# Neighbour maximum of a two-layer graph network: pooling ahead of counting, count work in the layer ends, tile-wise layer ends, last two groups stored wide

### What is the reference?

```python
def _sage_pool_layer(x, src, dst, Wp, bp, Ws, Wn, b):
    h_pool = relu(x @ Wp.T + bp)
    agg = segment_max(take(h_pool, src, axis=0), dst, num_segments=N)
    deg = segment_sum(ones, dst, num_segments=N)
    h_neigh = where(deg[:, None] > 0, agg, 0)
    return x @ Ws.T + h_neigh @ Wn.T + b

h = relu(_sage_pool_layer(x, src, dst, ...layer 1))
x = layernorm(x + _sage_pool_layer(h, src, dst, ...layer 2))   # first block
x = layernorm(x + segment_sum(x[dst], src))                     # second block
# third block: three attention layers over the edges (they use log(count))
# fourth block: three layers of a mixture of experts (they use count / degree)
```

### What does the change do?

- `adjacency` turns x and computes the pooled features of the first layer (with the bias as a matmul of one row) before the counting loop; ScalarE applies the ReLU and VectorE makes the second part.
- Degrees come out of the counting matmuls themselves, through a column of ones; the turning of the counts, their copy, and the place of each node's last edge leave `adjacency`. The places are made on TensorE at the start of `sage` and on VectorE at its second group.
- Floor, mask and logarithm of the counts move from GpSimd to VectorE and ScalarE behind the last group of the first layer; the turned counts too; their scaling by the degree moves from `propagate` to the end of the second layer.
- The gathered rows are no longer multiplied by a mask: a node without edges gathers a row of zeros.
- What follows the gather (turn, copy, weights, ReLU, pooling of the second layer, splitting; or residual and layer norm) goes tile by tile instead of over all five tiles at once. The product of each node's own features is computed ahead of the gather.
- Each group's store is cut in two transfers (112 and 13 partitions); the last two groups are laid out so that each partition writes five rows that lie together.

The core of the diff:

```diff
@@ adjacency, TensorE @@
+                pe.wait_ge(g.x_loaded, 16)
+                for t in range(T):
+                    last = nc.tensor.transpose(g.wide(0)[:, t * P:(t + 1) * P], g.xa[:, t, :], g.ident[0:P, 0:P])
+                last.then_inc(x_turned, 1)
+                pe.wait_ge(g.sage_loaded, 16 * 12)
+                pe.wait_ge(x_t_ready, 1)
+                for t in range(T):
+                    to = psum[0:P, 2 * 512 + t * D:2 * 512 + (t + 1) * D]
+                    nc.tensor.matmul(to, g.x_t[:, 0, t * P:(t + 1) * P], g.w_sage[:, 0, :], start=True, stop=False)
+                    last = nc.tensor.matmul(to, g.ones[0:1, 0:P], g.b_pool[0:1, 0, :], start=False, stop=True)
+                last.then_inc(pooled, 1)
+                clear((0, 1))
+                pe.wait_ge(pool_ready, 1)
+                clear((2, 3))
...
-                for s in range(T):
-                    for d in range(T):
-                        to = row_main(s)[:, d * P:(d + 1) * P] if d < 4 else row_rest(s)
-                        last = nc.tensor.transpose(to, g.count_t[:, d, s * P:(s + 1) * P], g.ident[0:P, 0:P])
-                last.then_inc(turned, 1)
@@ sage, TensorE, behind the last group @@
-                    pe.wait_ge(agg_masked, layer + 1)
+                    pe.wait_ge(rows_copied, base + GROUPS)
+                    if layer == 0:
+                        turn_counts()
+                    else:
+                        spread_degree()
                     for t in range(T):
-                        last = nc.tensor.transpose(g.wide(0)[:, t * P:(t + 1) * P], agg_n[:, t, :], g.ident[0:P, 0:P])
-                    last.then_inc(agg_turned, 1)
+                        add_self(layer, t)
+                    if layer:
+                        pe.wait_ge(count_scaled, 1)
+                    for t in range(T + 1):
+                        if t < T:
+                            pe.wait_ge(agg_fetched[t], 16 * (layer + 1))
+                            if t >= 3:
+                                pe.wait_ge(agg_ready, T * layer + t - 2)
+                            nc.tensor.transpose(agg_turned_at(t), agg_n[:, t, :], g.ident[0:P, 0:P]).then_inc(agg_turned, 1)
+                        if t:
+                            add_neighbours(layer, t - 1)
@@ sage, stores @@
-                        sp.dma_start(max_rows[:, ds(group, 1), :, :].rearrange("p o j f -> p (o j) f"), rows[:, n % 2, :, :]).then_inc(rows_stored[n % 2], 16)
+                        for lo, hi in ((0, SPRAY), (SPRAY, P)):
+                            if side_by_side(group):
+                                sp.dma_start(wide_rows[ds(group, 1), lo:hi, :].rearrange("o p f -> (o p) f"),
+                                             rows[lo:hi, n % 2, :, :].rearrange("p j f -> p (j f)")).then_inc(rows_stored[n % 2], 16)
+                            else:
+                                sp.dma_start(max_rows[ds(group, 1), lo:hi, :, :].rearrange("o p j f -> (o p) j f"),
+                                             rows[lo:hi, n % 2, :, :]).then_inc(rows_stored[n % 2], 16)
@@ sage, GpSimd @@
-                pool.tensor_copy(g.log_count[:, :, :], g.count_t[:, :, :]).then_inc(self_added, 1)
...
-                pool.tensor_scalar(far[:, :, :], g.log_count[:, :, :], 0.0, -BIG, ALU.is_le, ALU.mult).then_inc(far_ready, 1)
-                pool.wait_ge(far_ready, 1)
-                pool.tensor_scalar(g.log_count[:, :, :], g.log_count[:, :, :], 1.0, None, ALU.max).then_inc(count_floored, 1)
@@ sage, VectorE @@
+                def floor_counts():
+                    chain.link(nc.vector.tensor_copy(g.log_count[:, :, :], g.count_t[:, :, :]))
+                    for t in range(T):
+                        block_t = g.log_count[:, t, t * P:(t + 1) * P]
+                        last = nc.vector.tensor_tensor(block_t, block_t, g.ident[0:P, 0:P], ALU.add)
+                    chain.link(last)
+                    chain.link(nc.vector.tensor_scalar(far[:, :, :], g.log_count[:, :, :], 0.0, -BIG, ALU.is_le, ALU.mult))
+                    nc.vector.tensor_scalar(g.log_count[:, :, :], g.log_count[:, :, :], 1.0, None, ALU.max).then_inc(count_floored, 1)
...
+                def scale_counts():
+                    dve.wait_ge(degree_spread, 1)
+                    dve.wait_ge(count_ready, T)
+                    for t in range(T):
+                        last = nc.vector.tensor_tensor(g.count[:, t, :], g.count[:, t, :], g.wide(6)[0:P, :], ALU.mult)
+                    last.then_inc(count_scaled, 1)
...
+                    if layer == 0:
+                        floor_counts()
+                    else:
+                        scale_counts()
+                        dve.wait_ge(log_ready, 1)
+                        chain.link(nc.vector.tensor_tensor(g.log_count[:, :, :], g.log_count[:, :, :], far[:, :, :], ALU.add))
@@ sage, VectorE, end of the block (propagate the same) @@
-                chain.link(nc.vector.tensor_tensor(g.res[:, :, :], sums, g.xa[:, :, :], ALU.add))
-                chain.link(g.layernorm_vector(chain, g.res, g.xa, 1))
+                for t in range(T):
+                    dve.wait_ge(summed, T + t + 1)
+                    nc.vector.tensor_tensor(g.res[:, t, :], g.bank(t)[0:P, 0:D], g.xa[:, t, :], ALU.add).then_inc(added, 1)
...
+                dve.wait_ge(std_ready, 1)
+                g.normalise(g.res, g.xa, 0)
```

More of the change, by code:

```diff
@@ L380, in _ @@
                 act.dma_start(g.keep_all[:, :], g.keep_row[0:E].partition_broadcast(FULL)).then_inc(g.edges_spread, 16)
+                act.wait_ge(x_turned, 1)
+                nc.scalar.copy(g.x_t[:, 0, :], g.wide(0)).then_inc(x_t_ready, 1)
+                act.wait_ge(pooled, 1)
+                sums = psum[0:P, 2 * 512:2 * 512 + T * D]
+                nc.scalar.activation(g.parts[:, 0, :, :].rearrange("p t f -> p (t f)"), sums, ACT.Relu)
+                nc.scalar.activation(pool_n[:, :, :].rearrange("p t f -> p (t f)"), sums, ACT.Relu).then_inc(pool_ready, 1)
                 act.wait_ge(flag_ready, 1)
@@ L556, in _ @@
                 dve.wait_ge(counts_ready, 1)
[L557 to L578, removed]
+                rests = psum[0:P, REST:REST + T * FULL].rearrange("p (t n) -> p t n", n=FULL)
+                for t in (3, 4):
+                    nc.vector.tensor_copy(g.count_t[:, t, 0:WIDE], row_main(t)).then_inc(counts_copied_v, 1)
+                nc.vector.tensor_copy(g.degree[:, :], rests[:, :, P])
+                nc.vector.tensor_copy(g.count_t[:, :, WIDE:N], rests[:, :, 0:P]).then_inc(counts_copied_v, 1)
                 g.dve_links = chain.done
@@ L595, in sage @@
     AHEAD = 3
-    assert GROUPS * N == E and (GROUPS - AHEAD) % 2 == 0
+    LAST = 2
+    SPRAY = 112
+    TURN_BANKS = (5, 6, 7)
+    assert GROUPS * N == E and (GROUPS - AHEAD - LAST) % 2 == 0
     with ExitStack() as ctx:
@@ L612, in sage @@
         rows = sb("rows", [P, 2, T, D])
+        last_place = sb("last_place", [P, T])
         agg_n = g.xb
@@ L643, in sage @@
         rows_stored = [sem(f"rows{k}_stored") for k in range(2)]
-        agg_fetched = sem("agg_fetched")
-        agg_masked = sem("agg_masked")
+        agg_fetched = [sem(f"agg{t}_fetched") for t in range(T)]
         agg_turned = sem("agg_turned")
+        count_turned = sem("count_turned")
+        count_ready = sem("count_ready")
+        degree_spread = sem("degree_spread")
+        count_scaled = sem("count_scaled")
+        added = sem("sage_added")
+        stats_ready = sem("sage_stats_ready")
+        mean_ready = sem("sage_mean_ready")
+        std_ready = sem("sage_std_ready")
         psum = g.psum
@@ L669, in over_groups, with side_by_side @@
                 step(n, n, n // 2)
-            with eng.Fori(0, (GROUPS - AHEAD) // 2) as i:
+            with eng.Fori(0, (GROUPS - AHEAD - LAST) // 2) as i:
                 for n in range(AHEAD, AHEAD + 2):
                     step(n, i * 2 + n, i + n // 2)
+            for n in range(GROUPS - LAST, GROUPS):
+                step(n, n, n // 2)
+        def side_by_side(group):
+            return isinstance(group, int) and group >= GROUPS - LAST
         def stores(layer, parity):
@@ L706, in any_order, with sorted_runs @@
                                 spread(k, i * BODY + (FIRST + j), t)
-                def sorted_runs(layer, wp):
-                    base = layer * GROUPS
[L710 to L713, removed]
+                    pe.wait_ge(agg_ready, T * (layer + 1))
+                    if layer == 0:
+                        turn_counts()
[4 more added lines that the diff above has]
+                        add_self(layer, t)
+                        add_neighbours(layer, t)
+                def sorted_runs(layer):
+                    base = layer * GROUPS
+                    if layer:
+                        for t in range(T):
+                            pe.wait_ge(x_t_ready, t + 1)
+                            to = g.bank(t)[0:P, 256:256 + D]
```

(77 more changed lines are left out.)

236 lines of the change are left out of this document (131 added, 105 removed).

### What did one profiled run look like?

How to read it: one execution, slowest core, us unless ns; L and a number is a source line. 1 busy time by engine, 2 the same in 40 slices (tenths; PEclk the granted TensorE clock), 3 DMA queues, 4 the chain that set the end, 5 groups by cost and what they waited for, 6 DMA issues and landing times. The chain is left out here.

```text
span 945.2 us, 15180 instructions
## 1 busy us (share of the span) xinstructions
PE 779.0 (82%) x4964; PEld 682.7 (72%) x4965; DVE 674.1 (71%) x1369; ACT 350.7 (37%) x557; POOL 62.8 (7%) x59
## 2 busy tenths in 40 slices
PE   3777339999827999954699898799999999999994
PEld 2555339999817999953588687668987789778983
DVE  8999689999807999944489597657545755566452
ACT  1776102111200112112188686426352454425530
POOL 7000450000020000004000000000000000000000
PEclk9999659999957999985699999889999899989995
DMA  7933002333310333320500000020122011110100
GB/s 160 175 130 112 1 1 78 87 87 88 86 36 21 87 86 87 87 80 14 198 2 1 1 2 1 1 89 2 47 88 89 0 44 44 44 44 0 44 0 14
DMA packets 61888, 53.39 MB, mean 56 GB/s; under 512 B 3534, under 2 KB 58151, under 8 KB 61477
## 3 DMA queue, kind: packets, MB, share of 16 engines
q1 hardware_dynamic: 59787, 41.30, 15.3%
q10 hardware_dynamic: 628, 10.52, 3.9%
q0 software_dynamic: 1440, 1.15, 1.0%
HBM read 31.42 MB, written 21.52 MB: 56 GB/s over the span
## 5 line engine op out<-in xcount | busy, mean ns | idle before, releaser
L721 PE MATMUL psum<-src_hot,parts 125*128 125x312 f32 (+1 forms) x1320 | 210.3, 314 | 29.4 <-DVE src_hot L912 22.7
L721 PEld LDWEIGHTS psum<-src_hot,parts 125*128 125x128 f32 x1320 | 193.8, 191 | 38.6 <-issue 34.8
L912 DVE TENSOR_SCALAR src_hot<-src_all,node_col 125x626 fp32r (+1 forms) x330 | 156.2, 549 | 0.0
L786 ACT COPY rows<-psum 125x640 f32<-125x640 f32 x66 | 45.8, 694 | 238.0 <-PE psum L729 234.3
L921 DVE TENSOR_TENSOR_SCAN running<-keep_all,running,psum 128x625 f32<-128x625 f32 (+1 forms) x64 | 97.3, 1520 | 3.7 <-PE psum L721 3.6
L1806 DVE TENSOR_TENSOR hidden_lo<-hidden_row,hidden_hi 128x640 fp32r<-128x640 f32 x48 | 39.6, 826 | 67.2 <-ACT hidden_row L1720 67.0
L438 PE MATMUL psum<-onehot,dst_hot 125*125 125x500 bf16 x185 | 56.8, 392 | 26.5 <-DVE onehot L528 26.5
L1522 PE MATMUL psum<-w_hi,hidden_hi 128*128 128x256 f32 x240 | 70.6, 294 | 7.5 <-DVE hidden_lo L1806 7.5
L1720 ACT ACTIVATE hidden_hi<-psum,b_strong 128x640 fp32r<-128x640 f32 x48 | 38.2, 795 | 85.4 <-PE psum L1522 84.5
L1522 PE MATMUL psum<-w_lo,hidden_hi 128*128 128x256 f32 x240 | 67.9, 283 | 0.0
L1522 PE MATMUL psum<-w_hi,hidden_lo 128*128 128x256 f32 x240 | 67.8, 282 | 0.0
(11 more groups left out here) (265 smaller groups left out, 1424.7 us busy)
## 6 DMA issues: line engine op xcount, KB each, us to landing
max_rows<-rows SPq DMA_DIRECT2D x66, 312.5 KB
w_raw<-in_L_gnn_strong_W SPq DMA_DIRECT2D x24, 512.0 KB, 4.4
keep_all<-keep_row ACTq DMA_DIRECT2D x1, 5156.2 KB
src_all<-src_row ACTq DMA_DIRECT2D x1, 5035.4 KB
w_raw<-in_L_gnn_weak_W SPq DMA_DIRECT2D x6, 512.0 KB, 4.8
b_weak<-in_L_gnn_weak_b SPq DMA_DIRECT2D x1, 1500.0 KB
xa<-in_x SPq DMA_DIRECT2D x1, 312.5 KB
out_x<-xb SPq DMA_DIRECT2D x1, 312.5 KB
```

What stands on the lines that cost most here:

```text
L721: last = nc.tensor.matmul(messages(n, hi)[:, lo:hi], parts[:, part, s, :], src_hot[:, n % 2, s, lo:hi], start=k == 0, stop=k == 2 * T - 1)
L786: nc.scalar.copy(rows[:, n % 2, :, :].rearrange("p j f -> p (j f)"), turned_rows(n)).then_inc(rows_copied, 1)
L912: last = nc.vector.tensor_scalar(src_hot[:, n % 2, t, :], g.src_all[:, ds(group * N, N + 1)], g.node_col[:, t:t + 1], None, ALU.is_equal)
```

### How long did it take before?

| | before |
|---|---|
| device time, median of 3 | 948.74 us (947.77 to 950.74) |
| the profiled execution, its own time | 946.9 us |
| its span in the profile | 945.2 us |
| VectorE busy | 674.1 us, 71% |
| TensorE busy (matmul) | 779.0 us, 82% |
| GpSimd busy | 62.8 us, 7% |
| mean granted TensorE clock | 0.908 |
| last count copied out of PSUM | at 97.7 us |
| groups of the first layer, from first one-hot to last scan | 129.95 to 257.3 us |
| groups of the second layer, the same | 288.79 to 414.9 us |
| `propagate` | 450.3 to 463.7 us |

### What happened to the run time?

The kernel now needs 5.5% less time.

The kernel after takes 897.0 us (median of 4, 895.77 to 898.1), the kernel before 948.92 us (median of 4, 947.77 to 950.74). The ratio is 0.9451 with a 95% interval of 0.9431 to 0.947: 52 us less.

The account below looks back on a forecast made before the run. Between the groups, one chain of dependent steps sets the time; inside them VectorE and TensorE stay nearly always busy. Savings 31 + 13.5 + 12 + 4 - 1.5 = 59 us take 948.7 to 890 us, range 879 to 903.

Parts of the forecast that it names:

- The forecast of 31 us: Between the last count copy and the first one-hot of layer one: one-hots begin about 1.3 us after the copy, saving about 31 us.
- pooling ahead of the counting loop: Start of the kernel: pooling before the counting loop may delay that loop by 1 to 2 us.
- a wait of the loop for weights: Counting loop, part of the feared slower outcome: it waits some 25 us for weights behind the big edge broadcasts; not expected in full.
- The second mis-sized step: End of layer one: tile by tile, 4 to 5 us behind the gather instead of 15.6; the stretch saves 13 to 14 us.
- The gathers' landing: End of layer one: stores in more pieces make the gather land 2 to 3 us sooner.
- The end of layer two: From 414.97 to 450.32 us, the same chain as layer one's end: it ends at about 438.5 us, saving 12 us.
- VectorE's work on the attention weights: End of layer two: VectorE still does the attention weights before the tile sums, within the 12 us saving.
- `propagate` gave 3.0 us against 4: Second block: 2.43 us of spreading go and the tile-wise norm gives about 1.5 us, together 4 us saved.
- the price: Delay of the counting loop by the pooling put before it, 1 to 2 us, entered in the sum as 1.5 us.
- The way to the other side: VectorE count work collides with gather issue, some 20 us per layer end, plus the weights wait: about 955 us; slower 0.02.

### Why was the prediction right, and where its steps were off?

The prediction was 890 us with a range of 879 to 903; 897.0 us lies inside, 7 us above the likeliest case. The saving forecast was 59 us; 52 were measured, 49.9 between the two profiles.

**The main cause of the outcome is the stretch between the end of counting and the first group of layer one: 34.5 us became 3.5.** The forecast of 31 us was met. The largest piece of it was two VectorE operations that split the pooled features beside GpSimd's work on the counts. With that work alone moved off GpSimd in the kernel before, they went from 10.54 and 6.77 us to 0.49 and 0.83 us, the first one-hot column of layer one came 14.15 us sooner, and the kernel went from 946.85 to 924.89 us, of which 7.1 us lie in blocks three and four with the output matmuls, whose work the move leaves as it is. The other half is read from the traces, not from a run of its own: turning the counts, degrees and places took 97.7 to 105.8 us, and turning x and pooling 107.0 to 112.7 us, all of which left this stretch.

**The step that was mis-sized most: pooling ahead of the counting loop was put at 1 to 2 us, and the end of counting came 9.6 us later.** The loop began at 29.17 instead of 19.93 us and then took 0.4 us longer. The early pooling waits for all twelve small loads, the last of which arrived at 19.5 us; with the two loads that it needs put first, it began at 14.25 us and the counting loop 5.3 us sooner, and the kernel took 890.2 us. The other 3.9 us are the pooling itself, 7.2 us of matmuls as slow as those at a granted clock of 0.50 elsewhere, and the ReLU and split behind it, for which VectorE stood idle with its columns still to build; building these ahead of the split was not tried. The prediction did name a wait of the loop for weights, some 25 us long, but as a rival that its sum left out; it came in part. The profile before could not show it, since nobody then needed these loads before 109 us.

**The second mis-sized step: behind the last gather of layer one, 4 to 5 us were estimated and 9.3 measured**, so the stretch gave 7.9 us and not 13.5. The estimate named neither the ten pooling matmuls nor the clock. While TensorE waited for the gathers its granted clock fell to 0.50 (1.2 GHz), and the ten then took 7.1 us. Putting the pooling among the tiles brought 2.1 us. Keeping TensorE busy with matmuls whose result nobody reads kept it at 2.4 GHz, cut the 9.3 us to 6.15 and the stretch by 2.7; in the whole time, 895.1 us, this is not told apart. So the granted clock, and not the order alone, held this stretch up. The gathers' landing, put at 2 to 3 us sooner, came 1.6 us sooner: they began 2.4 us sooner, but took 0.8 us longer to issue and land.

**The end of layer two was right in size**: 12.2 us against 12. By the two traces most of it, 10.7 us, lies behind the landing of the last gather: ten of fifteen matmuls that stood there now run while the gathers are on their way, and the rest go tile by tile. No run takes this part back alone. The stores are the smaller part: with them put back as they were, the gathers started 3.1 and 4.3 us later at the two layer ends (the forecast had 2 to 3 us at each), the stretches grew by 3.1 and 2.1 us, and the kernel took 903.6 us. VectorE's work on the attention weights does lie ahead of the tile sums, as was forecast: it ended at 402.27 us and the first sum was added at 402.31. `propagate` gave 3.0 us against 4; its fifty matmuls took 7.62 us instead of 6.60, and why stays open.

**Something was gained that was not forecast**: 5.5 us between the profiles in blocks three and four, whose work is unchanged; 4.1 of them in the output matmuls, 9.3 us at the 1.2 GHz level in the profile before and 5.2 us at 2.4 GHz in the one after. Since the same matmuls took between 5.2 and 9.0 us in variants of the kernel after, this is not put down to the change, though it stands in the 49.9 us. Without it the change is worth about 44 us by these two profiles.

The terms of the sum against the profiles, forecast and measured: 31 and 31.0, 13.5 and 7.9, 12 and 12.2, 4 and 3.0, the price 1.5 and 9.6; and 5.4 us gained in the parts left out. The unforecast gain hides part of the two shortfalls, so it is in part luck that the time lies well inside the range: without these 5.4 us it would stand near 902, at its upper edge.

**The way to the other side** that the prediction feared, count work on VectorE colliding with the issue of the gathers at some 20 us for each layer end, is there, but small: single gather issues took 1.68 us (layer one) and 3.12 us (layer two) instead of 1.19, about 3 us in all and not 40, since VectorE's count work is 7 us long and mostly done before the first gather. In layer one the first gather also began 4.4 us behind the last copy of the maxima, in layer two 2.9; whether VectorE's work beside it is the reason, no run shows. The 955 us given for this rival add 40 and 25 us to the forecast; layer ends longer by 20 us than they were before, as it says, would have come to about 979.

### What carries over to other kernels?

Look for an operation that takes many times what the same operation takes elsewhere in the trace, and at what the other engines do beside it: here two operations of 0.5 and 0.8 us had grown to 10.5 and 6.8, and moving their neighbour brought the first group 14 us forward, more than any other single step tested here. Work moved ahead of a loop takes its loads with it: give the loop's forerunner a semaphore of its own and issue its loads first, because a wait for a whole group of loads costs the last of them. And a chain of short matmuls behind a wait should be costed at the clock that TensorE has after that wait; finer tiling helps little where TensorE is already the one that is busy (here 2.1 us).

### What did the runs show that was not expected?

- A matmul of one row (a bias, 1 by 128) takes TensorE as long as one of 128 rows: in the early pooling both kinds follow each other at 0.72 us (two instructions each), so that half of its 7.2 us is bias.
- From 19.6 to 26.8 us of the kernel after, the row of the granted clock reads 1.0 while a pooling matmul takes 0.72 us, as at 0.50 later. The trace holds no record of the clock ahead of 44.6 us, so this 1.0 is not a measurement; a counting matmul of 500 columns took 0.62 us until 33.6 us and 0.38 from 34.05 us on, and the durations decide there.
- The clock of TensorE in the unchanged last matmuls differs between executions and variants: 5.2 to 9.3 us for the same 30 matmuls. That is as much as several of the effects studied here, so the effects here are read in the trace at the place where they act, and not from the whole time alone.
- A store over 125 partitions used 0.3 of the DMA engines; cut into 112 and 13 partitions it used up to 0.9, and with that and the wide rows of the last two groups the gathers started 3.1 and 4.3 us sooner.
